# A convolution chain: the 64-channel gather stage's corner sums moved to TensorE, and PSUM banks dealt out anew in the 256-channel stages

## The chip, the cores and the metric

One core of a Trainium2 chip runs the whole program. The metric is the device time of one execution in microseconds (us), median of several runs. Differences of up to about 0.2% (some 13 us) can't be told from no change.

## The reference

The input is x of shape 2 x 256 x 64 x 64 in float32. Four layers follow each other. The first is group norm and self-attention with four heads over 4096 pixels, the second adds a position term, and the last two are built on deformable convolution. The core of both is a bilinear gather: nine taps for each pixel, four corners for each tap, each corner a row of channels read at a computed place and weighted.

```python
out = gather(y0, x0) * (wy0 * wx0)[:, None] + gather(y0, x0 + 1) * (wy0 * wx1)[:, None] + gather(y0 + 1, x0) * (wy1 * wx0)[:, None] + gather(y0 + 1, x0 + 1) * (wy1 * wx1)[:, None]
...
samp = _bilinear(h, y, x) * mask[:, None]                      # 64 channels
out = jnp.einsum('bckhw,ock->bohw', samp, w2.reshape(w2.shape[0], w2.shape[1], 9))
...
h = jax.nn.relu(_bn(h, bn2_g, bn2_b, bn2_m, bn2_v))
h = _bn(_conv1x1(h, w3), bn3_g, bn3_b, bn3_m, bn3_v)
return jax.nn.relu(h + x)
```

The 64-channel form (third layer) runs once for each of the two images. The 256-channel form (fourth layer) has two such convolutions in a row (`layer` 0 and 1), so it runs four times.

## The kernel before

Every engine has its own instruction list, written out by hand, and meets the others through semaphores. All five lists pass through common barriers (`arrived`, `go_...`), so the program is a row of stages that do not overlap. For each image b the stages are: load and norm, attention, projection, the table of corners and the offsets for 64 channels, the corner weights and indices, **the 64-channel gather stage**, then twice: norm, table and offsets for 256 channels, indices, **the 256-channel gather stage**. Tensors named `arena` in the profile are slices of one large SBUF tensor.

**The 64-channel gather stage** works on NT = 32 tiles of 128 pixels.
- POOL (GpSimd) copies the nine indices of a tile into `IS2` (L596) and issues nine indirect DMAs (L601), one for each tap. Each brings 128 rows of 4 x 64 floats from the corner table into `G2[p]`, of which there are two. It waits for `g2_free` ahead of a tile.
- DVE (VectorE) copies the tile's 36 weights into `WS2` (L1556), waits for the nine gathers, multiplies all 2304 values by their weights in place (L1562), adds corners 0 and 1 to corners 2 and 3 (L1566, 1152 values, then `g2_free`), adds the two halves (L1572, 576 values) into `SM2`, and later adds the tile's result into X (L1581, twice).
- PE (TensorE) transposes `SM2` in five pieces into PSUM (L877), waits until ACT has copied them out, multiplies with w2 (L883), waits for ACT's relu, and multiplies with w3 (L891).
- ACT (ScalarE) copies the transposed pieces (L1109) and makes `H2` (L1112).

The loop over tiles is a hardware loop (`Fori`) of two tiles on each engine.

**A 256-channel gather stage** goes through 72 steps j, which are 8 pixel chunks g of 512 pixels times 9 taps k. For each step POOL issues four indirect DMAs of 128 x 1024 floats (L637) into a ring of 16 slots, and may go on when DVE has finished a slot's earlier content (`samp_ready`). ACT scales corner 0 into PSUM (L1165), DVE adds corners 1 to 3 (L1654), four times each; the last sum goes to `SAMP[j % 2]`. PE transposes it (L935, eight instructions), ACT copies it out of PSUM into `ST[j % 2]` (L1175), and PE multiplies it with the tap's weights (L946). The order on PE is written out: step j's transposes, and behind them the products of step j - 1:

```python
transposes(0)
for j in range(1, KK * NCH):
    pe.wait_ge(st_ready, CH)
    pe.sem_inc(st_ready, -CH)
    transposes(j)
    tap(j - 1)
```

PSUM has eight banks. In this stage banks 0 and 1 hold the running sums, banks 2 and 3 the transposed samples (one set, so `st_ready` is waited for ahead of each step's transposes), and banks 4 to 7 the products of two chunks in turn. After nine taps a chunk's products are moved out, by ACT in layer 0 (L1181) and by DVE in layer 1 (L1640).

## Time and profile before

| what | value |
|---|---|
| median of 3 runs | 6753.62 us (6746.07 to 6754.57) |
| the profiled execution: its own time | 6745.44 us |
| the profiled execution: span from first to last instruction | 6743.7 us |
| mean granted TensorE clock | 0.89 of full speed |
| busy share: PE, DVE, ACT, POOL | 80%, 74%, 51%, 30% |

The busy shares are means over stages with different limits, so they say little about one stage. Attention takes the largest part of the span and the change does not touch it. The two 64-channel gather stages run from about 1785 to 2257 us and from about 5147 to 5618 us. The four 256-channel gather stages take about 381 to 389 us each.

### The profile page before, as it was taken

The numbers are of one execution on the slowest core, as the hardware profiler recorded it, in microseconds if no ns is written. First come the engines' busy times: TensorE is split into PE (matmuls) and PEld (weight loads), VectorE is DVE, ScalarE is ACT, GpSimd is POOL, SyncE is SP. The second block draws the span as 40 slices with busy tenths as digits, with TensorE's granted clock in tenths as the row PEclk, the third lists the DMA queues.
The fourth block names the chain that finished last, engine by engine and source line by source line (L and its number), as shares of the span: only waits on it lengthen the run. The fifth ranks groups of instructions, "written<-read, shape, count | busy, mean of one in ns | idle before, by whom it ended". The sixth has DMA issues, their size and how long they took to land. (4 is left out here: it accounts for less than half of the span.)

```text
span 6743.7 us, 126038 instructions
## 1 busy us (share of the span) xinstructions
PE 5420.3 (80%) x38156; PEld 3711.4 (55%) x38156; DVE 4984.1 (74%) x12163; ACT 3472.3 (51%) x6593; POOL 2022.6 (30%) x2338
## 2 busy tenths in 40 slices
PE   5999989998533679878869999899984336798798
PEld 3777757776322444454437777577752225444544
DVE  4999979995333479759959998799953334797698
ACT  3888868884100135415538888688841001354254
POOL 0000000000377247427600000000003772573375
PEclk9999999999655789989989999999996557899899
DMA  2000000000222479759910000000002224797699
GB/s 67 3 3 3 3 21 3 4 3 28 61 82 82 117 269 409 291 192 410 388 47 3 3 3 3 21 3 4 3 28 66 82 83 121 289 409 271 213 410 359
DMA packets 369615, 819.33 MB, mean 121 GB/s; under 512 B 109347, under 2 KB 196710, under 8 KB 368387
## 3 DMA queue, kind: packets, MB, share of 16 engines
q0 software_dynamic: 193536, 679.59, 26.4%
q1 hardware_dynamic: 175874, 137.17, 7.3%
q8 instruction: 110, 1.80, 0.1%
q14 instruction: 95, 0.77, 0.0%
HBM read 709.75 MB, written 94.26 MB: 119 GB/s over the span
## 5 line engine op out<-in xcount | busy, mean ns | idle before, releaser
L1476 DVE TENSOR_SCALAR_CACHE_REDUCE arena<-ps 128x512 f32<-128x512 f32 x2048 | 1395.3, 682 | 89.1 <-DVEq L1475 87.0
L1496 DVE TENSOR_TENSOR arena<-ps,arena 128x512 f16<-128x512 f32 x2048 | 1404.7, 686 | 32.5 <-DVEq L1495 22.1
L637 POOL DMA_INDIRECT arena<-corners,arena x1152 | 1090.1, 946 | 985.4 <-POOLq L628 595.1
L767 PEld LDWEIGHTS ps<-arena 128*128 128x128 f16 x16384 | 1056.9, 97 | 553.2 <-issue 241.5
L1031 ACT ACTIVATE arena<-arena 128x1024 f32<-128x1024 f32 x1024 | 1175.6, 1148 | 323.0 <-ACTq L1029 323.0
L1038 ACT ACTIVATE arena<-ps 128x512 f16<-128x512 f32 x2048 | 1186.5, 592 | 236.7 <-ACTq L1037 221.4
L752 PE MATMUL ps<-arena 128*128 128x512 f16 x4096 | 1224.0, 381 | 85.3 <-PEq L750 83.0
L767 PE MATMUL ps<-arena 128*128 x16384 | 1248.9, 219 | 14.2 <-PEq L763 12.8
L781 PE MATMUL ps<-ident_s,arena 128*128 128x128 f32 x8192 | 1244.8, 274 | 0.6 <-issue 0.6
L1165 ACT ACTIVATE ps<-arena 128x256 f32<-128x256 f32 x1152 | 549.0, 478 | 1016.2 <-DMA arena<-corners,arena 985.3
L1654 DVE SCALAR_TENSOR_TENSOR ps<-arena,ps 128x256 f32<-128x256 f32 x2304 | 958.0, 484 | 130.8 <-DVEq L1648 82.4
L946 PE MATMUL ps<-arena 128*128 128x512 f32 x2304 | 1053.6, 601 | 0.0
L559 POOL TENSOR_TENSOR arena<-arena 128x64 f32<-128x64 f32 x256 | 81.9, 320 | 2800.7 <-POOLq L558 2800.7
L781 PEld LDWEIGHTS ps<-ident_s,arena 128*128 128x128 f32 x8192 | 863.7, 141 | 3.2 <-issue 0.8
L601 POOL DMA_INDIRECT arena<-corners,arena x576 | 690.1, 1198 | 209.2 <-issue 155.4
L946 PEld LDWEIGHTS ps<-arena 128*128 128x128 f32 x2304 | 422.9, 194 | 426.5 <-issue 426.5
L935 PE MATMUL ps<-ident_s,arena 128*128 128x128 f32 x2304 | 410.5, 291 | 251.4 <-DVE arena L1654 221.1
L935 PEld LDWEIGHTS ps<-ident_s,arena 128*128 128x128 f32 x2304 | 257.3, 142 | 527.8 <-DVE arena L1654 336.4
L1562 DVE TENSOR_TENSOR arena<-arena 128x2304 f32<-128x2304 f32 x64 | 163.7, 2558 | 517.2 <-DMA arena<-corners,arena 517.2
L877 PE MATMUL ps<-ident_s,arena 128*128 128x128 f32 x320 | 83.3, 426 | 531.0 <-PEq L875 531.0
L1654 DVE SCALAR_TENSOR_TENSOR arena<-arena,ps 128x256 f32<-128x256 f32 x1152 | 499.1, 475 | 0.0
L752 PEld LDWEIGHTS ps<-arena 128*128 (+1 forms) x4096 | 373.4, 98 | 190.8 <-issue 167.5
(131 smaller groups left out, 4281.1 us busy)
## 6 DMA issues: line engine op xcount, KB each, us to landing
corners<-arena SPq DMA_DIRECT2D x256, 256.0 KB, 3.9
arena<-corners,arena POOLq DMA_INDIRECT x1728, 9.7
arena<-arena SPq DMA_DIRECT2D x192, 64.0 KB, 1.9
arena<-in_wd SPq DMA_DIRECT2D x4, 2304.0 KB, 8.2
X<-in_x SPq DMA_DIRECT2D x2, 4096.0 KB, 12.5
attn_scratch<-arena SPq DMA_DIRECT2D x256, 32.0 KB, 1.5
arena<-attn_scratch SPq DMA_DIRECT2D x16, 512.0 KB
corners<-arena SPq DMA_DIRECT2D x128, 64.0 KB, 2.2
```

Of the source, the lines that this page charges most:

```text
L601: pool.indirect_dma_start(G2[p][:, k, :], None, table64, bass.IndirectOffsetOnAxis(ap=IS2[p][:, k:k + 1], axis=0)).then_inc(g2_ready[p], 16)
L637: pool.indirect_dma_start(G3[slot].rearrange("p a c -> p (a c)"), None, table256, bass.IndirectOffsetOnAxis(ap=IDX3[:, 4 * g + t, k:k + 1] ...
L752: last = mm(ps[:, g % 2, :], qs.rearrange("p a n -> p (a n)")[:, bass.ds(t * 128 + h * PIX, 128)], KA.rearrange("p a n -> p (a n)")[:, bas ...
L767: last = mm(ps[:, 6 + p, 0:2 * D], part[:, g % 4, k * 128:(k + 1) * 128], V[:, bass.ds(j * NHEAD + 2 * pair + h, 1), :, :].rearrange("p o ...
L781: last = tr(ps[:, 2 + g % 4, k * 128:(k + 1) * 128], S[p][:, (4 * g + k) * 128:(4 * g + k + 1) * 128], ident_s[:, :])
L935: last = tr(ps[:, 2 + half, t * 128:(t + 1) * 128], SAMP[j % 2][:, t, half * 128:(half + 1) * 128], ident_s[:, :])
L946: last = mm(ps[:, 4 + 2 * (g % 2) + oh, :], WD[:, k, half, oh * 128:(oh + 1) * 128], ST[j % 2][:, half, :], start=(k == 0 and half == 0), ...
L1031: af(S[p][:, at], S[p][:, at], ACT.Exp, bias=nmx[p], accum_out=rs[p][:, i:i + 1]).then_inc(prob_ready, 1)
L1038: af(P1[:, g % 4, :], ps[:, 2 + g % 4, :], ACT.Copy).then_inc(p1_ready, 1)
L1476: v.tensor_scalar(S[p][:, g * CHUNK:(g + 1) * CHUNK], ps[:, g % 2, :], float(D) ** -0.5 / QK_SCALE ** 2, -3.0e38, ALU.mult, ALU.max, accum ...
L1496: v.tensor_tensor(P2[:, g % 4, :], ps[:, 2 + g % 4, :], P1[:, g % 4, :], ALU.subtract).then_inc(p2_ready, 1)
L1654: v.scalar_tensor_tensor(SAMP[j % 2][:, t, :] if corner == 3 else acc, G3[4 * (j % 4) + t][:, corner, :], W4_3[:, 4 * g + t, k, corner:cor ...
```

## The change

**In the 64-channel stage:**
- `G2` has three buffers in place of two. The index copy and `IS2` are gone, and the indirect DMAs read `IDX2` directly.
- DVE's weights go to a corner of PSUM bank 5 in place of an SBUF tile. One multiply writes `PR2`, of which there are two, in the order corner, tap, channel. Both additions are gone.
- PE forms the sums: for each of five 128-column pieces of `PR2` four fp32 matrix products with the identity, one for each corner, add up in PSUM. The product's stationary operand is the slice of `PR2`, so the result comes out transposed. These 20 products stand where five transposes stood (a 64-column remainder included). The zero fill of `SM2` by POOL (L576) is gone with it.
- The order on PE is `summed(t)`, then `mixed(t - 1)` with the products of w2 and w3. ACT copies tile t + 1's sums ahead of tile t's relu. DVE multiplies tiles 0 and 1, and then runs tile t's multiply ahead of tile t - 2's addition into X.
- The semaphore `weighted` counts DVE's multiplies. POOL waits for it from the fourth tile on, PE ahead of each tile. All loops of this stage are written out.

**In the 256-channel stages:** step j's transposes go to banks 2 and 3 or 4 and 5 in turn, the products of every chunk to banks 6 and 7. PE waits for `st_ready` behind the next step's transposes, and at each chunk but the first, ahead of the first tap, for the chunk before to be moved out (`out_half`).

```diff
-        IS2 = [bot.f32(KK, dt=I32) for _ in range(2)]
-        WS2 = [bot.f32(KK * 4) for _ in range(2)]
-        A2 = bot.f32(KK, 2 * CB)
-        SM2 = [bot.f32(5 * 128) for _ in range(2)]
+        G2 = [bot.f32(KK, 4 * CB) for _ in range(3)]
+        PR2 = [bot.f32(4, KK * CB) for _ in range(2)]
...
-                for p in range(2):
-                    pool.memset(SM2[p], 0.0).then_inc(pool_step, 1)
...
-                with pool.Fori(0, NT // 2) as t2:
-                    for p in range(2):
-
-                        pool.wait_ge(g2_free, 1)
-                        pool.sem_inc(g2_free, -1)
-                        pool.tensor_copy(IS2[p], IDX2[:, bass.ds(2 * t2 + p, 1), :]
-                                                                 .rearrange("p a k -> p (a k)")).then_inc(pool_step, 1)
...
-                        for k in range(KK):
-                            pool.indirect_dma_start(G2[p][:, k, :], None, table64,
-                                                        bass.IndirectOffsetOnAxis(ap=IS2[p][:, k:k + 1], axis=0)).then_inc(g2_ready[p], 16)
+                for t in range(NT):
+                    if t >= 3:
+                        pool.wait_ge(weighted, b * NT + t - 2)
+                    for k in range(KK):
+                        pool.indirect_dma_start(G2[t % 3][:, k, :], None, table64,
+                                                bass.IndirectOffsetOnAxis(ap=IDX2[:, t, k:k + 1], axis=0)).then_inc(g2_ready[t % 3], 16)
...
-                with pe.Fori(0, NT // 2) as t2:
-                    for p in range(2):
-                        pe.wait_ge(sm_ready, 1)
-                        pe.sem_inc(sm_ready, -1)
-                        for i in range(5):
-                            last = tr(psf[:, i * 128:(i + 1) * 128], SM2[p][:, i * 128:(i + 1) * 128],
-                                      ident_s[:, :])
...
+                def summed(t):
+
+                    pe.wait_ge(weighted, b * NT + t + 1)
+                    for i in range(5):
+                        rows = 128 if i < 4 else CB
+                        for q in range(4):
+                            last = mm(ps[0:rows, 6 * (t % 2) + i // 4, (i % 4) * 128:(i % 4 + 1) * 128],
+                                      PR2[t % 2][:, q, i * 128:i * 128 + rows], ident_s[:, :],
+                                      start=(q == 0), stop=(q == 3))
+                    last.then_inc(smt_ps, 1)
+
+                def mixed(t):
+
+                    p = t % 2
+                    pe.wait_ge(smt_ready, 2)
+                    pe.sem_inc(smt_ready, -2)
+                    for i in range(5):
+                        rows = 128 if i < 4 else CB
+                        last = mm(ps[0:CB, 2, 0:128], w2_s[0:rows, i, :], SMT2[p][0:rows, i, :],
+                                  start=(i == 0), stop=(i == 4))
+                    last.then_inc(d_ready, 1)
+                    pe.wait_ge(h2_ready, 1)
+                    pe.sem_inc(h2_ready, -1)
+                    pe.wait_ge(e_free, 1)
+                    pe.sem_inc(e_free, -1)
+                    for oh in range(CH):
+                        last = mm(ps[:, 3 + p, oh * 128:(oh + 1) * 128], w3_s[:, oh * 128:(oh + 1) * 128],
+                                  H2[p], start=True, stop=True)
+                    last.then_inc(e_ready, 1)
+
+                summed(0)
+                for t in range(1, NT):
+                    summed(t)
+                    mixed(t - 1)
+                mixed(NT - 1)
...
-                                last = tr(ps[:, 2 + half, t * 128:(t + 1) * 128],
+                                last = tr(ps[:, 2 + 2 * (j % 2) + half, t * 128:(t + 1) * 128],
...
                         g, k = divmod(j, KK)
-                        if k == 0 and g >= 2:
-                            pe.wait_ge(out_half, CH * (g - 1))
+                        pe.wait_ge(st_ready, CH)
+                        pe.sem_inc(st_ready, -CH)
+                        if k == 0 and g >= 1:
+                            pe.wait_ge(out_half, CH * g)
                         for oh in range(CH):
                             for half in range(CH):
-                                last = mm(ps[:, 4 + 2 * (g % 2) + oh, :],
+                                last = mm(ps[:, 6 + oh, :],
...
                     transposes(0)
                     for j in range(1, KK * NCH):
-                        pe.wait_ge(st_ready, CH)
-                        pe.sem_inc(st_ready, -CH)
                         transposes(j)
                         tap(j - 1)
-                    pe.wait_ge(st_ready, CH)
-                    pe.sem_inc(st_ready, -CH)
                     tap(KK * NCH - 1)
...
-                with act.Fori(0, NT // 2) as t2:
-                    for p in range(2):
-                        act.wait_ge(smt_ps, 1)
-                        act.sem_inc(smt_ps, -1)
-                        act.sem_inc(sm_free, 1)
-                        af(SMT2[p].rearrange("p a b -> p (a b)"), psf[:, 0:5 * 128], ACT.Copy).then_inc(smt_ready, 1)
-                        act.wait_ge(d_ready, 1)
...
+
+                    act.wait_ge(smt_ps, b * NT + t + 1)
+                    af(SMT2[t % 2][:, 0:4, :].rearrange("p a b -> p (a b)"), ps[:, 6 * (t % 2), :],
+                       ACT.Copy).then_inc(smt_ready, 1)
+                    af(SMT2[t % 2][0:CB, 4, :], ps[0:CB, 6 * (t % 2) + 1, 0:128], ACT.Copy).then_inc(smt_ready, 1)
+
+                staged2(0)
+                for t in range(NT):
+                    if t + 1 < NT:
+                        staged2(t + 1)
+                    act.wait_ge(d_ready, 1)
+                    act.sem_inc(d_ready, -1)
+                    af(H2[t % 2], ps[0:CB, 2, 0:128], ACT.Relu, scale=bnf[:, 2:3], bias=bnf[:, 3:4]).then_inc(h2_ready, 1)
...
-                            af(ST[j % 2][:, half, :], ps[:, 2 + half, :], ACT.Copy).then_inc(st_ready, 1)
+                            af(ST[j % 2][:, half, :], ps[:, 2 + 2 * (j % 2) + half, :], ACT.Copy).then_inc(st_ready, 1)
...
-                            af(OUT[:, oh, chunk(g)], ps[:, 4 + 2 * (g % 2) + oh, :], ACT.Identity,
+                            af(OUT[:, oh, chunk(g)], ps[:, 6 + oh, :], ACT.Identity,
...
-                def sample(t, turn, p):
-
-                    v.tensor_copy(WS2[p], W4_2.rearrange("p a k c -> p (a k c)")[:, bass.ds(t * KK * 4, KK * 4)]).then_inc(dve_step, 1)
+                def weigh(t):
+
+                    w = ps[:, 5, (t % 2) * KK * 4:(t % 2 + 1) * KK * 4]
+                    v.tensor_copy(w, W4_2[:, t, :, :].rearrange("p k c -> p (k c)")).then_inc(dve_step, 1)
...
-                    dve.wait_ge(g2_ready[p], (b * (NT // 2) + turn + 1) * 16 * KK)
-                    dve.sem_inc(gathers_seen, 1)
-                    corner4 = G2[p].rearrange("p k (q c) -> p (k q) c", q=4)
-                    v.tensor_tensor(corner4, corner4, WS2[p].unsqueeze(2).to_broadcast([128, KK * 4, CB]),
-                                         ALU.mult).then_inc(dve_step, 1)
-                    dve.wait_ge(dve_step, 1)
-                    dve.sem_inc(dve_step, -1)
-                    v.tensor_tensor(A2, G2[p][:, :, 0:2 * CB], G2[p][:, :, 2 * CB:4 * CB], ALU.add).then_inc(dve_step, 1)
...
-                    dve.sem_inc(g2_free, 1)
...
-                    v.tensor_tensor(SM2[p][:, 0:KK * CB].rearrange("p (k c) -> p k c", k=KK),
-                                        A2[:, :, 0:CB], A2[:, :, CB:2 * CB], ALU.add).then_inc(sm_ready, 1)
+                    uses = b * ((NT + 2 - t % 3) // 3) + t // 3 + 1
+                    dve.wait_ge(g2_ready[t % 3], uses * 16 * KK)
+                    if t >= 2:
+                        dve.wait_ge(smt_ps, b * NT + t - 1)
+                    v.tensor_tensor(PR2[t % 2].rearrange("p q (k c) -> p k q c", k=KK),
+                                    G2[t % 3].rearrange("p k (q c) -> p k q c", q=4),
+                                    w.rearrange("p (k q) -> p k q", q=4).unsqueeze(3).to_broadcast([128, KK, 4, CB]),
+                                    ALU.mult).then_inc(weighted, 1)
+
+                def residual(t):
+
+                    p = t % 2
                     dve.wait_ge(e_ready, 1)
                     dve.sem_inc(e_ready, -1)
...
-                    last.then_inc(dve_step, 1)
-                    dve.wait_ge(dve_step, 1)
-                    dve.sem_inc(dve_step, -1)
-                    dve.sem_inc(e_free, 1)
-                sample(0, 0, 0)
-                with dve.Fori(0, NT // 2 - 1) as t2:
-                    for p in range(2):
-                        sample(2 * t2 + 1 + p, t2 + p, 1 - p)
-                        residual(2 * t2 + p, p)
-                sample(NT - 1, NT // 2 - 1, 1)
-                for p in range(2):
-                    residual(NT - 2 + p, p)
+                    last.then_inc(e_free, 1)
+
+                weigh(0)
+                weigh(1)
+                for t in range(2, NT):
+                    weigh(t)
+                    residual(t - 2)
+                residual(NT - 2)
+                residual(NT - 1)
```

Three places in the order of instructions. The first is POOL's list in the 64-channel stage. `corners64` is the corner table in HBM, and the rows before are the body of the hardware loop, two tiles:

```order
L591 UNCONDITIONAL_BRANCH [waits pool_step,go_pool]
L596 ISA [waits g2_free]
L596 COPY arena<-arena 128x9
L601 DMA arena<-corners64,arena 128x256 [waits pool_step]
L601 DMA arena<-corners64,arena 128x256 x8
L596 ISA [waits g2_free]
L596 COPY arena<-arena 128x9
L601 DMA arena<-corners64,arena 128x256 [waits pool_step]
L601 DMA arena<-corners64,arena 128x256 x8
L591 REGISTER_ALU
L591 COMPARE_AND_BRANCH
```

```order
L584 DMA arena<-corners64,arena 128x256 [waits pool_step,go_pool]
L584 DMA arena<-corners64,arena 128x256 x26
L584 DMA arena<-corners64,arena 128x256 [waits weighted]
L584 DMA arena<-corners64,arena 128x256 x8
L584 DMA arena<-corners64,arena 128x256 [waits weighted]
L584 DMA arena<-corners64,arena 128x256 x8
```

The copy is gone and three tiles' gathers are issued ahead of the first wait, which is for `weighted`.

The second is PE's list at the start of the same stage (before: the first half of the loop's body; after: tiles 0 and 1). In names, `w2_s` and `w3_s` are the weights, and a row that names `ident_s` is a transpose before and a product with the identity after:

```order
L872 UNCONDITIONAL_BRANCH [waits go_pe]
L877 MATMUL ps<-ident_s,arena 128x128 [waits sm_ready]
L877 MATMUL ps<-ident_s,arena 128x128 x4
L883 MATMUL ps<-arena,w2_s 64x128 [waits smt_ready]
L883 MATMUL ps<-arena,w2_s 64x128 x4
L891 MATMUL ps<-arena,w3_s 128x128 [waits h2_ready,e_free]
L891 MATMUL ps<-arena,w3_s 128x128
```

```order
L861 MATMUL ps<-ident_s,arena 128x128 [waits go_pe,weighted]
L861 MATMUL ps<-ident_s,arena 128x128 x15
L861 MATMUL ps<-ident_s,arena 64x128 x4
L861 MATMUL ps<-ident_s,arena 128x128 [waits weighted]
L861 MATMUL ps<-ident_s,arena 128x128 x15
L861 MATMUL ps<-ident_s,arena 64x128 x4
L873 MATMUL ps<-arena,w2_s 64x128 [waits smt_ready]
L873 MATMUL ps<-arena,w2_s 64x128 x4
L881 MATMUL ps<-arena,w3_s 128x128 [waits h2_ready,e_free]
L881 MATMUL ps<-arena,w3_s 128x128
L861 MATMUL ps<-ident_s,arena 128x128 [waits weighted]
L861 MATMUL ps<-ident_s,arena 128x128 x15
```

Five transposes became 20 products, and the next tile's products now stand between a tile's sums and its use of ACT's copy.

The third is PE's list in a 256-channel stage, from the transposes of step j = 1 to the first tap:

```order
L935 MATMUL ps<-ident_s,arena 128x128 [waits st_ready,samp_ready]
L935 MATMUL ps<-ident_s,arena 128x128
L935 MATMUL ps<-ident_s,arena 128x128 [waits samp_ready]
L935 MATMUL ps<-ident_s,arena 128x128
L935 MATMUL ps<-ident_s,arena 128x128 [waits samp_ready]
L935 MATMUL ps<-ident_s,arena 128x128
L935 MATMUL ps<-ident_s,arena 128x128 [waits samp_ready]
L935 MATMUL ps<-ident_s,arena 128x128
L946 MATMUL ps<-arena 128x512 x4
L935 MATMUL ps<-ident_s,arena 128x128 [waits st_ready,samp_ready]
```

```order
L931 MATMUL ps<-ident_s,arena 128x128 [waits samp_ready]
L931 MATMUL ps<-ident_s,arena 128x128
L931 MATMUL ps<-ident_s,arena 128x128 [waits samp_ready]
L931 MATMUL ps<-ident_s,arena 128x128
L931 MATMUL ps<-ident_s,arena 128x128 [waits samp_ready]
L931 MATMUL ps<-ident_s,arena 128x128
L931 MATMUL ps<-ident_s,arena 128x128 [waits samp_ready]
L931 MATMUL ps<-ident_s,arena 128x128
L944 MATMUL ps<-arena 128x512 [waits st_ready]
L944 MATMUL ps<-arena 128x512 x3
```

The wait for `st_ready` moved from the first transpose of a step to the first tap behind it.

## Rows read from the trace of the kernel before

**Rows 1.** The page's head: the span.

```profile
span 6743.7 us, 126038 instructions
```

**Rows 2.** Busy time of each stretch: the first image's 64- and 256-channel gather stages.

```profile
core 0: us, PE busy (x) PEld busy (x) DVE busy (x) ACT busy (x) POOL busy (x), PEclk, DMA share, GB/s
1786.00:2244.00 458.00, 150.56 (x589) 119.32 (x589) 166.89 (x185) 35.94 (x62) 351.65 (x319) 0.50 0.29 82
...
2425.00:2806.00 381.00, 332.96 (x1124) 161.83 (x1125) 347.37 (x857) 207.32 (x441) 271.77 (x288) 0.97 1.00 397
```

**Rows 3.** Timeline of one 64-channel tile: start, length, instruction, idle before.

```profile
1900.09 2.56 DVE L1562 TENSOR_TENSOR arena<-arena 128x2304 f32<-128x2304 f32 x1 [7.67 <-DMA arena<-corners,arena]
1900.46 3.01 POOL L601 DMA_INDIRECT arena<-corners,arena  x1 [0.30 <-issue]
1902.80 1.36 DVE L1566 TENSOR_TENSOR arena<-arena 128x1152 f32<-128x1152 f32 x1
1903.78 1.20 POOL L601 DMA_INDIRECT arena<-corners,arena  x1 [0.30 <-issue]
1904.51 0.76 DVE L1572 TENSOR_TENSOR arena<-arena 128x576 f32<-128x576 f32 x1 [0.35 <-DVEq L1571]
1905.18 0.60 DVE L1581 SCALAR_TENSOR_TENSOR X<-ps,bn3s,X 128x128 f32 x2
1905.28 0.94 POOL L601 DMA_INDIRECT arena<-corners,arena  x1 [0.30 <-issue]
...
1907.76 2.37 PE L883 MATMUL ps<-arena,w_s 128*64 128x128 f32 x10 [1.05 <-PEq L881]
...
1911.01 1.19 PE L891 MATMUL ps<-arena,w_s 64*128 64x128 f32 x4 [0.88 <-PEq L889]
...
1912.48 0.20 POOL L596 COPY arena<-arena 128x9 int32 x1
1913.51 0.97 POOL L601 DMA_INDIRECT arena<-corners,arena  x1 [0.83 <-POOLq L599]
```

**Rows 4.** The multiply's line, first image: count, shortest, median, longest, first and last start.

```profile
L1562 DVE TENSOR_TENSOR arena<-arena x32: 2557/2559/2560, 1799.8 to 2243.9; 128x2304 f32<-128x2304 f32 x32
```

**Rows 5.** The gather lines of both stages, over the whole span.

```profile
L601 POOL DMA_INDIRECT arena<-corners,arena x576: 942/946/3087, 1786.6 to 5601.6; - x192
...
L637 POOL DMA_INDIRECT arena<-corners,arena x1152: 939/946/1015, 2424.7 to 6713.3; - x192
```

**Rows 6.** The transposes' line in the 64-channel stage.

```profile
L877 PE MATMUL ps<-ident_s,arena x320: 417/421/450, 1805.1 to 5610.7; 128*128 128x128 f32 x160
```

**Rows 7.** Timeline, 256-channel layer 0, a chunk's end.

```profile
2488.37 1.27 ACT L1181 ACTIVATE arena<-ps,vec_s 128x512 f32<-128x512 f32 x2
...
2488.70 0.60 PE L935 MATMUL ps<-ident_s,arena 128*128 128x128 f32 x4
...
2490.40 3.60 PE L946 MATMUL ps<-arena 128*128 128x512 f32 x8
```

**Rows 8.** Windows that differ in the granted clock (third column from the end).

```profile
2441.00:2446.00 5.00, 4.52 (x11) 2.54 (x12) 4.53 (x12) 2.46 (x6) 3.77 (x4) 0.50 1.03 412
2447.00:2452.00 5.00, 5.00 (x19) 2.56 (x19) 4.71 (x13) 2.52 (x7) 3.78 (x4) 1.00 1.04 411
1755.00:1768.00 13.00, 10.58 (x32) 6.91 (x30) 5.57 (x14) 0.00 (x0) 0.00 (x0) 0.50 0.38 76
```

**Rows 9.** The zero fill ahead of the offset stage.

```profile
1702.36 0.63 POOL L576 MEMSET arena<- 128x640 f32 x1 [0.15 <-POOLq L578]
```

**Rows 10.** The 64-channel stage's last addition into X.

```profile
2256.57 0.61 DVE L1581 SCALAR_TENSOR_TENSOR X<-ps,bn3s,X 128x128 f32<-128x128 f32 x2 [6.56 <-DVEq L1578]
```

**Rows 11.** Who waited behind the wait for st_ready (L956), whole span.

```profile
  PE ps L935: 29.8, 34
```

**Rows 12.** Timeline, 256-channel layer 1, a chunk's end.

```profile
3044.85 0.75 DVE L1640 SCALAR_TENSOR_TENSOR arena<-ps,vec_s,X 128x512 f32<-128x512 f32 x1 [0.75 <-PE ps L946]
...
3048.52 4.78 PE L946 MATMUL ps<-arena 128*128 128x512 f32 x8
```

More of the change, by code:

```diff
@@ L145, in program @@
         IDX2 = bot.f32(NT, KK, dt=I32)
-        G2 = [bot.f32(KK, 4 * CB) for _ in range(2)]
-        IS2 = [bot.f32(KK, dt=I32) for _ in range(2)]
-        WS2 = [bot.f32(KK * 4) for _ in range(2)]
-        A2 = bot.f32(KK, 2 * CB)
-        SM2 = [bot.f32(5 * 128) for _ in range(2)]
+        G2 = [bot.f32(KK, 4 * CB) for _ in range(3)]
+        PR2 = [bot.f32(4, KK * CB) for _ in range(2)]
         SMT2 = [bot.f32(5, 128) for _ in range(2)]
@@ L242, in program @@
         mask_ready = sem("mask_ready")
-        g2_ready0 = sem("g2_ready0")
-        g2_ready1 = sem("g2_ready1")
-        g2_free = sem("g2_free")
-        sm_ready = sem("sm_ready")
-        sm_free = sem("sm_free")
+        g2_ready = [sem(f"g2_ready{i}") for i in range(3)]
+        weighted = sem("weighted")
         smt_ps = sem("smt_ps")
@@ L871, in _ @@
                 pe.sem_inc(go_pe, -1)
-                with pe.Fori(0, NT // 2) as t2:
-                    for p in range(2):
-                        pe.wait_ge(sm_ready, 1)
-                        pe.sem_inc(sm_ready, -1)
-                        for i in range(5):
-                            last = tr(psf[:, i * 128:(i + 1) * 128], SM2[p][:, i * 128:(i + 1) * 128],
-                                      ident_s[:, :])
-                        last.then_inc(smt_ps, 1)
-                        pe.wait_ge(smt_ready, 1)
-                        pe.sem_inc(smt_ready, -1)
-                        for i in range(5):
-                            last = mm(ps[0:CB, 2, 0:128], w2_s[:, i, :], SMT2[p][:, i, :],
-                                      start=(i == 0), stop=(i == 4))
-                        last.then_inc(d_ready, 1)
-                        pe.wait_ge(h2_ready, 1)
-                        pe.sem_inc(h2_ready, -1)
-                        pe.wait_ge(e_free, 1)
-                        pe.sem_inc(e_free, -1)
-                        for oh in range(CH):
-                            last = mm(ps[:, 3 + p, oh * 128:(oh + 1) * 128], w3_s[:, oh * 128:(oh + 1) * 128],
-                                      H2[p], start=True, stop=True)
-                        last.then_inc(e_ready, 1)
@@ L1103, in _, with staged2 @@
                 act.sem_inc(go_act, -1)
[L1104 to L1112 removed]
+                def staged2(t):
+                    act.wait_ge(smt_ps, b * NT + t + 1)
[9 more added lines that the diff above has]
+                    af(H2[t % 2], ps[0:CB, 2, 0:128], ACT.Relu, scale=bnf[:, 2:3], bias=bnf[:, 3:4]).then_inc(h2_ready, 1)
                 act.drain().then_inc(arrived, 1)
@@ L1577, in residual @@
+                def residual(t):
+                    p = t % 2
                     dve.wait_ge(e_ready, 1)
                     dve.sem_inc(e_ready, -1)
-                    at = bass.ds(t * 128, 128)
+                    at = slice(t * 128, (t + 1) * 128)
                     for oh in range(CH):
@@ L1639, in output @@
                             dve.wait_ge((o_half, mm_done)[oh], (g + 1, KK * (g + 1))[oh])
-                            v.scalar_tensor_tensor(OUT[:, oh, chunk(g)], ps[:, 4 + 2 * (g % 2) + oh, :],
+                            v.scalar_tensor_tensor(OUT[:, oh, chunk(g)], ps[:, 6 + oh, :],
                                                    vec_s[:, B2, oh:oh + 1], X[:, oh, chunk(g)],
```

14 lines of the change are left out of this document (removed).

## The prediction

> **What bounds the kernel now.** The page's head gives a span of 6743.7 us [rows 1]; the execution's own time is 6745.4, 1.7 above it. This execution lies 8.2 below the median of the runs (6753.6). I make the sum against 6745.4 and add 8 at the end.
>
> I read the busy time by stretch first, since barriers keep the stages apart. In the 64-channel gather stage POOL is busy 351.65 of 458 us. PE is busy 150.56 at a granted clock of 0.50, DVE 166.89, and the DMA engines are used at 0.29 [rows 2]. In the 256-channel stage PE (332.96 of 381) and DVE (347.37) look fuller than POOL, but the DMA share is 1.00 at 397 GB/s [rows 2].
>
> The timeline of one 64-channel tile comes next [rows 3]. POOL's longest pause is 0.83 us; all others are the 0.30 between two gathers. DVE waits 7.67 us for the gathers. So POOL sets the pace there: the multiply starts 32 times, from 1799.8 to 2243.9 [rows 4], which is 444.1 / 31 = 14.33 us for a tile. A tile on POOL adds up so. Nine gathers of 0.946 [rows 5] and a gap of 0.30 make 11.25. The copy takes 0.20, and the pause behind it is 0.83 in place of 0.30, so together 0.73. One gather takes 3.01 and the next 1.20 in place of 0.95 [rows 3], which is 2.06 and 0.25. The sum is 14.29, against 14.33 measured. The long gather begins inside DVE's multiply and ends 0.8 after it, and the 1.20 one lies over the first addition.
>
> **The 64-channel stage, part by part.**
>
> *POOL.* The copy goes: -0.73 for each tile. The two additions go, and with them the stretched 1.20: -0.25. The multiply stays and is as large as before, but it now reads one tensor from SBUF and the other, the weights, from PSUM. No row has this very form. The nearest is DVE's work in the 256-channel stages, one input in SBUF and one in PSUM, on DVE 347 of 381 us [rows 2]; under it none of 1152 gathers took more than 1.015 us [rows 5]. I take that the 2.06 goes too, with 2.06 that stays as the other bound. The new wait for `weighted` costs nothing: tile t needs the multiply of tile t - 3, which ends about 6 us after that tile's last gather was issued, when two tiles (22.5 us) are still queued ahead of it. The pace becomes 11.25 us.
>
> The Trainium skill (SBUF — State Buffer, "SBUF: two separate sides") says that a VectorE operation with two SBUF inputs holds a port pair which GpSimd shares, exclusively and for the whole instruction. By that rule the multiply with one SBUF input holds nothing and the 2.06 goes. The trace agrees as far as the 3.01 us gather goes.
>
> *DVE.* A multiply of 2.56 [rows 3] (some 0.05 more for a PSUM operand, an estimate), the 0.2 weight copy and the addition into X of 0.60 make 3.4 of 11.25 us. It doesn't bind.
>
> *PE.* This is where the new work lands. A fp32 product is recorded as two matmuls: the five with w2 stand as ten [rows 3]. The 20 products are 40 records. At the granted clock of 0.50 (1.2 GHz) ten records of L883 take 2.37 and four of L891 1.19 [rows 3], each time with one record's run-out of 0.42 [rows 6] at the end. The pace is therefore (2.37 - 0.42) / 9 = 0.22 with 64 weight columns and (1.19 - 0.42) / 3 = 0.26 with 128. Forty records take 39 x 0.22 + 0.42 = 9.0 us at least and 39 x 0.26 + 0.42 = 10.6 at most. I take 10.4, since 32 of the 40 have 128 columns. Behind them come 2.37, a pause of 0.88 for ACT's relu, 1.19 [rows 3], and 0.2 for small gaps: **15.0 us at the half clock** (13.6 at least). At the full clock (2.4 GHz) the busy parts halve: four transposes took 0.60 [rows 7] where five take 1.30 at half. That gives 5.2 + 1.2 + 0.9 + 0.6 + 0.2 = **8.1 us**.
>
> So the clock decides whether PE stays under POOL's 11.25. Now it rests at 0.50 because PE is busy a third of the time. Two places of this trace speak to what follows. In the 256-channel stage PE starts cold at 2441 with fp32 work on 128 x 128 weights: 4.52 of 5 us busy at 0.50, and from 2447 on 1.00 [rows 8]. At the end of the offset stage it is busy 10.58 of 13 us, with weights of 64 x 81 and 81 x 128 and short moving operands, and stays at 0.50 all the time [rows 8]. The new products fill the array (128 x 128), and at the half clock they would come in 10 us bursts, so they resemble the first. If each burst begins cold and the clock rises after 5 us, 19 records are done by then, the other 21 take 21 x 0.13 = 2.7, and the rest 2.9: 10.6 us, still under 11.25. If PE did not fit, it would have no pause left, which is what keeps the clock up. I take 11.25 for the stage.
>
> *ACT* has two copies of 512 and 128 columns and the relu, under 2 us.
>
> *Both ends.* At the start the first gather need not wait for the copy: -1.2 (one copy and its wait). The fill of `SM2`, two of 0.63 [rows 9] between a longer one and the barrier, of which about 0.85 stuck out behind DVE: -0.85. At the end, the last multiply starts at 2243.9 [rows 4] and the stage's last instruction ends at 2257.2 [rows 10], 13.3 later. Afterwards behind it stand the multiply 2.7, 20 products, then the small products of tile 30 and of tile 31, since PE's order puts tile 30's behind tile 31's sums, and an addition: 2.7 + 5.2 + 2.7 + 2.7 + 1.3 = 14.6 at the full clock, 2.7 + 10.4 + 4.5 + 4.5 + 1.3 = 23.4 at half. I take +4, between +1 and +10.
>
> *Sum for one image:* 31 x (14.33 - 11.25) = 95.5, + 1.2 + 0.85 - 4 = 93.5. Two images: **-187 us**.
>
> **The 256-channel stages.** All cost terms are weighed against DMA. 288 gathers of 512 KB are 151 MB, at 397 GB/s [rows 2] 380 us of the 381. The wait for `st_ready` held PE back 34 times for 29.8 us in the whole span [rows 11]. ACT gives it behind its products for the next step, which wait for gathers, and the second half of a step's transposes waits for the same gathers through DVE. Moving it behind the transposes lets PE begin earlier and finish no earlier. Bounds: a gain of 30 at most, nothing if DMA covers it, and I take nothing. The new wait for `out_half` stands ahead of a chunk's first tap, and queued behind it are that tap and the next step's transposes, for which ACT and at last DVE and the ring's slots would wait. In layer 0 ACT moves a chunk out from 2488.37 to 2489.64 and the tap starts at 2490.40 [rows 7]: 0.76 us spare. In layer 1 DVE is done at 3045.60 and the tap starts at 3048.52 [rows 12]. So it costs nothing; with the cover gone it would be at most 28 times 1.3, or 36 us. After the last gather has landed the order on PE is the same as before.
>
> **Forecast.** 6745.4 - 187 = 6558 for an execution like the profiled one, + 8 = 6566 at the median's level; I write 6565. With the last tile's tail at +1 to +10 and a pace up to 11.4 in place of 11.25 (+9), the forecast's own range is 6558 to 6590. Chance 0.76.
>
> **The rivals.**
> 1. *PE becomes the bound in part.* The clock falls in the pauses and comes back late, so that PE needs more than 11.25 in many tiles. For it: the clock stayed low at 81% busy [rows 8]. Against it: PE in such a state has no pauses left. At a pace of 12.3: 62 x 1.05 = 65 more, 6631. Chance 0.10. The Trainium skill (TensorE: Matmul & The Clock Gate, "HAM oscillation — how this bites in real kernels") describes a kernel whose short bursts between waits each begin at the lower clock. By it the bursts here would start at 0.50, which is the 10.6 us worked out above; no row of before has this pattern at full load.
> 2. *PE never leaves the half clock* (the other side). The products then take 13.6 to 15.0 a tile, in place of 14.33. At 15.0: 62 x 0.67 = +42, ends +16: 6811. At 13.6: 62 x 0.73 = -45, ends +16: 6725. It decides for slower from a pace of about 14.1. For it: 81% busy without a rise at 1755 to 1768 [rows 8]. Against it: the rise at 2446. Chance 0.07, half of it slower.
> 3. *The multiply still holds POOL.* Then 2.06 stays: 13.31. 62 x 1.02 = 63, ends +4 in sum: 6695. The form differs from the row only in the operation. Chance 0.04.
> 4. *A 256-channel stage pays for its banks* by up to 36 us: 6600. Chance 0.03.
>
> **How the numbers follow.** The range 6545 to 6632 holds the forecast, rival 4 and half of rival 1; its lower end takes in a part of the 30 us. Differences within 0.2% (13 us) can't be told from none. Faster: 0.76 + 0.10 + 0.04 + 0.03 and a part of rival 2, 0.94. Same: 0.02. Slower: 0.04.
>
> **What the profile would show.** If right: multiplies 11.25 us apart, no gather over about 1.02 us, POOL busy 9 x 0.95 of it, PE's clock in the stage between 0.7 and 1.0, the 256-channel stages at 381 and 389 us as before. A gather of 3 us in each tile would mean rival 3. A clock of 0.50 with PE busy over 90% and POOL waiting for `weighted` would mean rival 2. A wait of L944 on `out_half` with a DMA share under 1.00 would mean rival 4. The forecast falls if the cost of a product or the clock is other than I took it.

## The result and the profile after

The two kernels were run in turn on one chip, eight times each.

| | before | after |
|---|---|---|
| median of 8 runs, us | 6748.82 (6746.07 to 6758.27) | 6565.20 (6548.13 to 6572.27) |
| ratio, 95% interval | | 0.9722 (0.9712 to 0.9733) |
| profiled execution, us (span) | 6745.44 (6743.7) | 6566.81 (6564.2) |
| mean granted clock | 0.890 | 0.932 |
| first multiply of the 64-channel stage, image 0 | 1799.8 | 1797.7 |
| pace of a tile, us | 14.33 | 11.25 |
| last multiply to the last addition's end, us, image 0 | 13.25 | 17.24 |

The new multiply's line, image 0 (columns as in [rows 4]):

```profile
L1561 DVE TENSOR_TENSOR arena<-arena,ps x32: 2553/2555/2555, 1797.7 to 2146.4; 128x2304 f32<-128x2304 f32 x32
```

The pace is (2146.4 - 1797.7) / 31 = 11.25 us (image 1: 14.31 before, 11.25 now). The gather lines of the two stages, over the whole span, answer to [rows 5]:

```profile
L584 POOL DMA_INDIRECT arena<-corners,arena x576: 942/946/1232, 1784.7 to 5416.8; - x192
...
L620 POOL DMA_INDIRECT arena<-corners,arena x1152: 939/946/1015, 2330.9 to 6533.7; - x192
```

No gather is held for 3 us any more. One tile on the timeline, beside [rows 3] (start, length, instruction, idle before it):

```profile
1898.94 2.56 DVE L1561 TENSOR_TENSOR arena<-arena,ps 128x2304 f32<-128x2304 f32 x1 [8.12 <-DMA arena<-corners,arena]
...
1899.91 0.95 POOL L584 DMA_INDIRECT arena<-corners,arena  x1 [0.31 <-issue]
1901.16 0.95 POOL L584 DMA_INDIRECT arena<-corners,arena  x1 [0.30 <-issue]
...
1901.55 6.49 PE L861 MATMUL ps<-ident_s,arena 128*128 128x128 f32 x40 [1.13 <-DVE arena L1561]
...
1907.87 1.40 PE L873 MATMUL ps<-arena,w_s 128*64 128x128 f32 x10
...
1910.15 0.68 PE L881 MATMUL ps<-arena,w_s 64*128 64x128 f32 x4 [0.89 <-PEq L879]
1910.15 2.55 DVE L1561 TENSOR_TENSOR arena<-arena,ps 128x2304 f32<-128x2304 f32 x1 [8.04 <-DMA arena<-corners,arena]
```

Gathers of 0.95 start inside the multiply and keep their length. POOL pauses 0.30 between any two, and DVE waits 8 us for them, so POOL still sets the pace. PE needs 9.28 us for this burst (1901.55 to 1910.83) and waits 1.9 for the next multiply.

Both gather stages of image 0 by stretch (columns as in [rows 2]), and a stretch inside the 64-channel stage:

```profile
1785.00:2163.00 378.00, 273.82 (x1728) 251.29 (x1728) 101.21 (x125) 38.56 (x96) 272.18 (x288) 0.79 0.35 101
2331.00:2712.00 381.00, 331.29 (x1125) 163.72 (x1126) 346.81 (x858) 207.26 (x442) 271.96 (x288) 0.97 1.00 397
1820.00:2120.00 300.00, 225.49 (x1432) 207.02 (x1431) 85.84 (x108) 31.79 (x79) 226.91 (x241) 0.80 0.37 106
```

The first went from 458 us to 378, PE's clock in it from 0.50 to 0.79. The second reads as before: 381 us, DMA share 1.00, 397 GB/s. PE's clock inside one burst, in windows of 1 us (the third column from the end, as in [rows 8]):

```profile
1902.50:1903.50 1.00, 1.00 (x6) 1.00 (x6) 0.00 (x0) 0.00 (x0) 0.86 (x1) 0.50 0.48 135
...
1904.50:1905.50 1.00, 1.00 (x7) 1.00 (x7) 0.00 (x0) 0.00 (x0) 0.69 (x2) 0.50 0.34 82
1905.50:1906.50 1.00, 1.00 (x9) 1.00 (x9) 0.00 (x0) 0.00 (x0) 0.69 (x2) 0.85 0.20 78
1906.50:1907.50 1.00, 1.00 (x10) 0.88 (x9) 0.00 (x0) 0.00 (x0) 0.69 (x2) 1.00 0.43 131
```

The burst that began at 1901.55 falls to 1.2 GHz after about 1 us and is back at 2.4 GHz some 3 us later. The bursts are not alike, though. Two that follow each other show both ends:

```profile
1957.77 7.73 PE L861 MATMUL ps<-ident_s,arena 128*128 128x128 f32 x40 [1.96 <-DVE arena L1561]
...
1969.02 4.86 PE L861 MATMUL ps<-ident_s,arena 128*128 128x128 f32 x40 [0.73 <-DVE arena L1561]
```

```profile
1957.00:1963.40 6.40, 5.63 (x26) 5.64 (x27) 1.34 (x4) 0.00 (x0) 4.83 (x6) 0.50 0.37 108
...
1968.30:1976.60 8.30, 6.70 (x54) 6.07 (x54) 1.29 (x4) 1.21 (x3) 6.17 (x8) 1.00 0.36 102
```

The first of them begins at 1.2 GHz and stays there for over 5 us, the second runs at 2.4 GHz throughout. A mean clock of 0.80 between two levels, 0.50 and 1.00, means that 40% of the time passed at the lower one, so 4.5 of a tile's 11.25 us. The Trainium skill (TensorE: Matmul & The Clock Gate, "HAM oscillation — how this bites in real kernels") tells of bursts between waits that each run at the lower clock. The trace agrees in part: some bursts begin at it, and others meet it late or not at all.

A chunk's end in 256-channel layer 0 answers to [rows 7]:

```profile
2394.56 1.27 ACT L1180 ACTIVATE arena<-ps,vec_s 128x512 f32<-128x512 f32 x2
...
2396.58 3.60 PE L944 MATMUL ps<-arena 128*128 128x512 f32 x8
```

ACT has moved the chunk out at 2395.83 and the tap starts 0.75 later: 0.76 before. In this stage PE now waits for DVE alone (what waited, what for, us, times, longest), where [rows 11] showed a hold behind `st_ready`:

```profile
PE ps L931 <- DVE arena L1642: 61.1, 71, 20.9
```

**Where the 178.6 us of the profiled pair went.** The first gather of each of the four 256-channel stages starts 93.8, 93.9, 179.9 and 179.2 earlier than before (2424.7, 2980.9, 5784.2 and 6339.6 then; 2330.9, 2887.0, 5604.3 and 6160.4 now). So image 0's 64-channel stage gives 93.8, and the two layers behind it add nothing. Image 1's first multiply starts 90.2 earlier, where 93.9 and some 2 more were due: about 6 us are lost in stages that the change does not touch. The last experiment comes back to this.

### The profile page after: what moved, and what is told of

It is laid out like the page before. It is cut to its first block and busy times, and to the rows that moved or that the text cites. A ratio compares the mean times of both kernels' runs of the same rounds, so it can differ in the third digit from the quotient of the medians.

```text
span 6564.2 us, 129046 instructions
## 1 busy us (share of the span) xinstructions
PE 5662.1 (86%) x40396; PEld 3978.0 (61%) x40396; DVE 4842.9 (74%) x12035; ACT 3474.3 (53%) x6657; POOL 1862.0 (28%) x2270
## 5 line engine op out<-in xcount | busy, mean ns | idle before, releaser
L620 POOL DMA_INDIRECT arena<-corners,arena x1152 | 1090.0, 946 | 985.0 <-POOLq L611 596.0
L764 PE MATMUL ps<-ident_s,arena 128*128 128x128 f32 x8192 | 1244.9, 274 | 0.6 <-issue 0.6
L584 POOL DMA_INDIRECT arena<-corners,arena x576 | 544.9, 946 | 339.4 <-issue 174.8
L931 PE MATMUL ps<-ident_s,arena 128*128 128x128 f32 x2304 | 408.5, 290 | 256.1 <-DVE arena L1642 255.9
L861 PE MATMUL ps<-ident_s,arena 128*128 128x128 f32 (+1 forms) x2560 | 423.6, 341 | 178.2 <-DVE arena L1561 178.2
L1561 DVE TENSOR_TENSOR arena<-arena,ps 128x2304 f32<-128x2304 f32 x64 | 163.5, 2554 | 529.8 <-DMA arena<-corners,arena 529.8
L861 PEld LDWEIGHTS ps<-ident_s,arena 128*128 128x128 f32 (+1 forms) x2560 | 400.5, 242 | 198.1 <-DVE arena L1561 190.4
```

What stands on the lines that cost most here:

```text
L620: pool.indirect_dma_start(G3[slot].rearrange("p a c -> p (a c)"), None, table256, bass.IndirectOffsetOnAxis(ap=IDX3[:, 4 * g + t, k:k + 1] ...
L764: last = tr(ps[:, 2 + g % 4, k * 128:(k + 1) * 128], S[p][:, (4 * g + k) * 128:(4 * g + k + 1) * 128], ident_s[:, :])
L861: last = mm(ps[0:rows, 6 * (t % 2) + i // 4, (i % 4) * 128:(i % 4 + 1) * 128], PR2[t % 2][:, q, i * 128:i * 128 + rows], ident_s[:, :], st ...
L931: last = tr(ps[:, 2 + 2 * (j % 2) + half, t * 128:(t + 1) * 128], SAMP[j % 2][:, t, half * 128:(half + 1) * 128], ident_s[:, :])
```

## The experiments

Experiments 1 to 4 ran beside the kernel before at 6745.23 us (9 runs, 6742.42 to 6755.33), 5 to 7 beside it at 6744.33 (9 runs, 6740.52 to 6753.73). In the comparison of the two kernels it stood at 6748.82, so a difference between an experiment and the kernel after is good to some 4 us. The experiments start from the kernel after unless said otherwise.

**1. The weights back in SBUF.** Everything else stays as after, so the multiply again has two inputs in SBUF.

```diff
+        WS2 = bot.f32(2 * KK * 4)
-                    w = ps[:, 5, (t % 2) * KK * 4:(t % 2 + 1) * KK * 4]
+                    w = WS2[:, (t % 2) * KK * 4:(t % 2 + 1) * KK * 4]
```

> The changed kernel, but the 36 weights of a tile are copied to SBUF and not to PSUM, so that the 2304-value multiply again reads two tensors from SBUF. Theory (the multiply's second SBUF operand held GpSimd): a gather of about 3 us comes back in each tile, the pace goes from 11.25 to 13.3 us, the time up by 62 x 2.06 = 128 us, to about 6693 us. Rival (the stretched gathers came from the additions or from the number of DVE instructions, not from where the weights lie): pace 11.25, time about 6565 us.

Measured: 6653.79 us (4 runs, 6651.40 to 6656.92), ratio 0.9864 (0.9849 to 0.9879). One tile of it:

```profile
1898.44 0.95 POOL L585 DMA_INDIRECT arena<-corners,arena  x1 [0.30 <-issue]
1898.69 2.56 DVE L1562 TENSOR_TENSOR arena<-arena 128x2304 f32<-128x2304 f32 x1 [9.29 <-DMA arena<-corners,arena]
1899.69 2.37 POOL L585 DMA_INDIRECT arena<-corners,arena  x1 [0.30 <-issue]
...
1901.68 0.39 DVE L1555 COPY arena<-arena 128x36 f32<-128x36 f32 x1
1902.37 0.95 POOL L585 DMA_INDIRECT arena<-corners,arena  x1 [0.30 <-issue]
```

The hold is back, so the place of 36 weights decides it. But it costs 1.42 a tile (2.37 against 0.95), not 2.06. The first gather was already under way when the multiply began and isn't held. The second starts 1.00 us into the multiply and ends at 1902.06, 0.81 after the multiply's end (1901.25). Before, the gather started 0.37 into it and ended 0.82 after it. So a held gather lasts what is left of the operation when it starts, and 0.81 more (1.56 + 0.81 = 2.37); its price is that, less the 0.95 that it takes anyway. The sum fits: 62 x 1.44 (12.69 - 11.25) = 89, and the kernel is 88.6 slower than after. The Trainium skill (SBUF — State Buffer, "SBUF: two separate sides") says that the shared port pair goes to whichever of the two starts first, for the whole instruction, and that the other blocks. The trace agrees on who is held: the gather that came first runs its 0.95, the later one waits. DVE's weight copy, which begins while the held gather still runs, ends with it (at 1902.07, and the gather at 1902.06) and takes 0.39 where 0.18 was its time in the kernel before, so the hold may go both ways; that was not tried.

**2. Only the weights in PSUM.** The kernel before with this one edit; copies, both additions and the transposes stay.

```diff
-        WS2 = [bot.f32(KK * 4) for _ in range(2)]
+        WS2 = [ps[:, 5, i * KK * 4:(i + 1) * KK * 4] for i in range(2)]
```

> The kernel before with one edit: the weights of the 64-channel stage lie in PSUM bank 5. Both additions, the index copy and the transposes stay. Theory: the 3.01 us gather is gone (-2.06 a tile). The additions still read two tensors from SBUF, and a gather that starts inside the first one ends about 0.8 us behind it, which is up to 0.95 more than the 0.25 of before. Pace 12.3 to 13.2 us in place of 14.33, time 6621 to 6681 us. Rival (where the weights lie does not matter): about 6749 us.

Measured: 6667.06 us (4 runs, 6661.20 to 6670.78), ratio 0.9881 (0.9866 to 0.9896). One tile:

```profile
1901.84 2.55 DVE L1562 TENSOR_TENSOR arena<-arena,ps 128x2304 f32<-128x2304 f32 x1 [6.77 <-DMA arena<-corners,arena]
1902.27 0.95 POOL L601 DMA_INDIRECT arena<-corners,arena  x1 [0.30 <-issue]
1903.52 0.94 POOL L601 DMA_INDIRECT arena<-corners,arena  x1 [0.30 <-issue]
1904.54 1.36 DVE L1566 TENSOR_TENSOR arena<-arena 128x1152 f32<-128x1152 f32 x1
1904.77 1.95 POOL L601 DMA_INDIRECT arena<-corners,arena  x1 [0.30 <-issue]
```

The 3.01 us gather is gone, but the gather that meets the first addition now takes 1.95 in place of 1.20: it ends 0.82 after that addition's end (1905.90). With the long hold ahead of it gone, a gather starts at another point of the addition. So a hold of 2.06 was traded for 0.75 more of another. The multiply's line gives the pace, (2202.6 - 1797.4) / 31 = 13.07:

```profile
L1562 DVE TENSOR_TENSOR arena<-arena,ps x32: 2553/2555/2556, 1797.4 to 2202.6; 128x2304 f32<-128x2304 f32 x32
```

62 x (14.33 - 13.07) = 78, and 78.2 was measured. The edit of one line gives 78 of the change's 183.6 us. PE's clock stays at 0.50 in the stage, as before (0.894 against 0.890 over the whole span), which shows that the clock is no part of this gain.

**3. The 256-channel part as before.** Two banks for transposes, four for results, and the waits where they stood.

```diff
-                                last = tr(ps[:, 2 + 2 * (j % 2) + half, t * 128:(t + 1) * 128],
+                                last = tr(ps[:, 2 + half, t * 128:(t + 1) * 128],
...
-                                last = mm(ps[:, 6 + oh, :],
+                                last = mm(ps[:, 4 + 2 * (g % 2) + oh, :],
```

> The changed kernel with the 256-channel stages as they were: one set of banks for the transposes, two for the products, the wait for st_ready ahead of the transposes. Theory (DMA sets the pace of these stages): the four stages stay at 381 and 389 us, time within 6 us of 6565. Rival A (the second set of transposed samples gave part of the gain): up to 30 us slower, 6595. Rival B (the single set of product banks costs something): faster by up to 36 us, 6529.

Measured: 6562.19 us (5 runs, 6558.27 to 6564.36), ratio 0.9727 (0.9714 to 0.9741), beside 0.9722 (0.9712 to 0.9733) for after. The 256-channel stage:

```profile
2331.00:2712.00 381.00, 336.11 (x1137) 163.38 (x1138) 349.59 (x864) 208.82 (x444) 269.11 (x285) 0.98 1.00 396
```

The DMA engines are full with either dealing of the banks. Banks and waits together are worth nothing that these runs can tell; they were not tried one by one.

**4. Two gather buffers in place of three.** POOL then needs the multiply of tile t - 2.

```diff
-        G2 = [bot.f32(KK, 4 * CB) for _ in range(3)]
+        G2 = [bot.f32(KK, 4 * CB) for _ in range(2)]
-                    if t >= 3:
-                        pool.wait_ge(weighted, b * NT + t - 2)
+                    if t >= 2:
+                        pool.wait_ge(weighted, b * NT + t - 1)
```

> The changed kernel with two gather buffers G2 in place of three; POOL waits from the third tile on for the multiply of tile t - 2. Theory: that multiply ends about 5.4 us after its tile's last gather was issued, and the next tile's nine gathers take 11.25 us, so POOL never waits. Pace 11.25, time about 6565 us. Rival (the third buffer is needed): POOL waits for weighted, at 1 us a tile 62 us more, 6627.

Measured: 6559.59 us (5 runs, 6558.36 to 6563.58), ratio 0.9726 (0.9712 to 0.9739). The multiply's line:

```profile
L1561 DVE TENSOR_TENSOR arena<-arena,ps x32: 2553/2555/2555, 1804.2 to 2153.0; 128x2304 f32<-128x2304 f32 x32
```

Again 11.25. The third buffer is worth nothing at this pace.

**5. Each corner sum's products twice.** 80 records a tile in place of 40; the second four start the sum anew, so the result is the same.

```diff
-                        for q in range(4):
+                        for q in (0, 1, 2, 3, 0, 1, 2, 3):
```

> The changed kernel with every corner product done twice: the four products of a piece are run, and then run again from start, which writes the same sums. PE has 80 records a tile in place of 40. In the changed kernel 40 records took 6.4 to 6.5 us, a mix of both clock levels. Theory (a PE that does not fit has no pause left, which keeps the clock at 2.4 GHz): 80 x 0.13 = 10.4 for the records, 1.4 + 0.9 + 0.7 for the rest, 0.3 for gaps, so a pace of about 13.7 us, POOL waits for weighted, granted clock near 1.0 in the stage, time 6565 + 62 x 2.45 = 6717 us. Rival (PE stays at 1.2 GHz under this kind of work): 80 x 0.26 + 4.6 = 25.4 us a tile, time about 7440 us.

Measured: 6613.75 us (4 runs, 6609.28 to 6617.09), ratio 0.9803 (0.9788 to 0.9818). The stretch inside the stage, to be read beside the same stretch of after:

```profile
1820.00:2120.00 300.00, 277.90 (x2346) 262.28 (x2345) 84.32 (x101) 30.13 (x75) 226.89 (x241) 1.00 0.37 106
```

PE is busy 93% of the time and its clock is 1.00, where after had 0.80 at 75%. One tile on PE:

```profile
1910.72 9.30 PE L861 MATMUL ps<-ident_s,arena 128*128 128x128 f32 x80
...
1913.42 2.55 DVE L1561 TENSOR_TENSOR arena<-arena,ps 128x2304 f32<-128x2304 f32 x1 [1.63 <-DMA arena<-corners,arena]
...
1919.86 1.40 PE L873 MATMUL ps<-arena,w_s 128*64 128x128 f32 x10
...
1922.74 3.50 PE L861 MATMUL ps<-ident_s,arena 128*128 128x128 f32 x29
```

PE goes on without a pause and needs 12.02 a tile (1910.72 to 1922.74); DVE's idle ahead of the multiply shrinks from 8 us to 1.63. A record at the full clock takes 9.30 / 80 = 0.116 us. The multiplies run from 1800.2 to 2164.4, 11.75 a tile on average: up to 1923.96 they come every 11.25 us, while PE falls behind, and after that every 12.02, as DVE now waits for PE's results. POOL does not wait: in the whole span it stood behind `weighted` twice, for 0.6 us together, although the expectation had it wait. That is 62 x 0.50 = 31 more, and the end of a stage is 9.4 us longer (2164.4 to 2191.04, 26.6 against 17.2): 31 + 19 = 50, and 48.6 was measured. The theory that PE, once it is the bound, keeps its clock is borne out. The time forecast for it, 6717, was 103 too high: a tile was put at 13.7 and takes 12.02, of which 1.1 lies in the records (10.4 against 9.30) and 0.6 in the rest (3.3 against 2.72).

**6. The index copy back.** Nine indices of a tile are copied ahead of its gathers, as before.

```diff
+                    pool.tensor_copy(IS2[t % 3], IDX2[:, t, :]).then_inc(pool_step, 1)
+                    pool.wait_ge(pool_step, 1)
+                    pool.sem_inc(pool_step, -1)
```

> The changed kernel with POOL's copy of a tile's nine indices ahead of its gathers. Theory (POOL sets the pace): 0.73 us more for each tile, pace 11.98, and 1.2 at the start: 62 x 0.73 + 2.4 = 48 us, time about 6613. Rival (another engine or the landing of the gathers sets the pace, so that the copy is hidden): about 6565 us.

Measured: 6606.82 us (4 runs, 6605.46 to 6609.24), ratio 0.9796 (0.9781 to 0.9811). POOL's rows at a tile's end:

```profile
1909.88 0.95 POOL L588 DMA_INDIRECT arena<-corners,arena  x1 [0.30 <-issue]
1910.83 0.21 POOL L584 COPY arena<-arena 128x9 int32<-128x9 int32 x1
1911.86 0.97 POOL L588 DMA_INDIRECT arena<-corners,arena  x1 [0.83 <-POOLq L586]
```

The copy costs 0.21, and 0.83 in place of 0.30 behind it. The multiplies go from 1792.5 to 2165.1, 12.02 apart: 0.77 more than after, 62 x 0.77 = 48 for the kernel, and 42 more than after was measured.

**7. The gathers ahead of the barrier, and the last two tiles in another order.** POOL starts a gather stage as soon as the indices are there (`idx_ready`), and passes the barrier later, ahead of the fourth tile (in a 256-channel stage ahead of step 4). PE runs tile 30's small products ahead of tile 31's sums, and ACT follows that order.

```diff
-                pool.wait_ge(go_pool, 1)
-                pool.sem_inc(go_pool, -1)
+                pool.wait_ge(idx_ready, 1)
+                pool.sem_inc(idx_ready, -1)
...
-                for t in range(1, NT):
+                for t in range(1, NT - 1):
                     summed(t)
                     mixed(t - 1)
+                mixed(NT - 2)
+                summed(NT - 1)
                 mixed(NT - 1)
...
+                dve.sem_inc(idx_ready, 1)
```

> The changed kernel with two edits meant to shorten it. POOL issues the first three tiles' gathers of the 64-channel stage, and the first 16 of a 256-channel stage, as soon as DVE has the indices, ahead of the barrier behind the corner weights. And at the end of the 64-channel stage PE runs tile 30's small products ahead of tile 31's sums. Theory: the weights take DVE some 5 us after the indices, which a 256-channel stage gains in full as DMA sets its pace: 4 x 5 = 20; a 64-channel stage gains 5 less what DVE's two-input products hold the first gathers, so 2 x 2 to 5; the order at the end gives 2 x 2.9. Sum 30 to 36 us, time about 6532. Rival (compute behind the gathers sets the pace of a 256-channel stage, DVE at 5.06 us a step): only the rest, 10 to 16 us, about 6552.

Measured: 6530.20 us (5 runs, 6523.92 to 6535.06), ratio 0.9680 (0.9667 to 0.9693), faster than both kernels; its span is 6532.7. The start of the first 256-channel stage, after:

```profile
2325.48 0.31 DVE L1391 CAST arena<-arena 128x288 int32<-128x288 f32 x1
...
2329.00 0.67 DVE L1414 TENSOR_TENSOR arena<-arena 128x288 f32<-128x288 f32 x1
2330.94 1.00 POOL L620 DMA_INDIRECT arena<-corners,arena  x1 [148.80 <-POOLq L611]
```

and with the edit:

```profile
2318.03 0.31 DVE L1402 CAST arena<-arena 128x288 int32<-128x288 f32 x1
...
2319.19 0.67 DVE L1417 TENSOR_TENSOR arena<-arena 128x288 f32<-128x288 f32 x1
2319.35 1.27 POOL L627 DMA_INDIRECT arena<-corners,arena  x1 [144.00 <-POOLq L615]
2320.01 0.67 DVE L1420 TENSOR_TENSOR arena<-arena 128x288 f32<-128x288 f32 x1
2320.83 0.67 DVE L1423 TENSOR_TENSOR arena<-arena 128x288 f32<-128x288 f32 x1
2320.92 1.28 POOL L627 DMA_INDIRECT arena<-corners,arena  x1 [0.30 <-issue]
```

From the cast of the indices to the first gather it was 5.46 us and is 1.32, less 0.65 for two gathers that now meet DVE's weight products and are held. That is 3.5 for each of four stages. In the 64-channel stages the time from the cast to the first multiply falls from 20.00 to 14.78 in image 0 and from 19.70 to 14.85 in image 1, 10.1 in sum. The new order at the end gives 1.1 in image 0 and nothing in image 1 (17.25 and 17.29), not the 2.9 that I had worked out for each. In image 0, from the last multiply to the last addition it is 16.16 (2140.69 to 2156.85), against 17.24, because tile 30's small products, which PE now runs first, end at 2144.78 and hold back tile 31's sums, whose operand was there at 2143.24. Together 14.0 + 10.1 + 1.1 = 25.2 of the 31.5 us between the two spans. The rest lies in stages that the edit does not touch, so that the 6532 expected was met in part by luck.

How much such stages vary shows at one point that all these kernels reach with the same code behind them, the cast of the 64-channel indices of image 0: it starts at 1777.72 in after, 1774.22 in experiment 3, 1784.28 in 4, 1780.20 in 5 and 1772.24 in 6. What moves it was not tried.

## Why the prediction held, and where its terms were off

The forecast was 6565, and 6565.2 was measured; the mechanism is the one forecast. It agrees to the microsecond by luck. At the level of the profiled execution I had 6558, and 6566.8 came; I had then added 8 for the profiled execution's place below the median, and it was 3.4 below the median of the eight runs shown with the result. The loss forecast was 187; it is 178.6 between the two profiled executions and 183.6 between the medians.

- **POOL's pace, 11.25:** right, 31 x 3.08 in image 0 and 31 x 3.05 in image 1. (Nine times 0.946 + 0.30 is 11.21 and not 11.25; the starts of two gathers lie 1.25 apart, and nine of that make 11.25.) Its three parts are not prices of their own, though. The copy, -0.73 a tile, measured 0.77 (experiment 6). The multiply's hold, -2.06, measured 1.42 in the kernel after (experiment 1), and its removal gave only 1.26 in the kernel before, with the additions still there (experiment 2). The additions, -0.25, would have cost 1.00 once the multiply was out of the way. Only the sum was safe, since it goes down to nine gathers with nothing between them. This is the step of my working that failed: I took the length of a held gather as the price of the operation, and it is the price of the moment at which the gather starts.
- **The multiply with one operand in PSUM holds nothing:** right; no gather takes over 1.23 us, and the 1.23 is the stage's first, which was as long before (1786.61). The 1.02 that I had named as the sign left that one out.
- **PE under POOL:** right that it fits. The burst that begins at the half clock takes 10.52 us (1957.77 to 1968.29), against 10.6 forecast for such a one, and the burst wholly at the full clock 7.65 (1969.02 to 1976.67), against 8.1. A record at the full clock takes 0.12 (experiment 5: 0.116), not 0.13. I had given the half clock 5 us of every burst; it takes from nothing to over 5, and 4.5 of a tile's 11.25 on average. The first rival, a PE that binds in part, did not come; experiment 5 shows what that state is: clock 1.00 and 12.02 us for twice the products. The second rival, a clock that stays at 0.50, did not come either: it is 0.79 over the stage.
- **The ends:** the first multiply of image 0 starts 2.1 earlier (1799.8 to 1797.7), against 1.2 + 0.85, but the agreement says little. From the cast of the indices to that multiply it is 20.81 us before and 20.00 now, so the copy at the start was worth 0.8, not 1.2. The other 1.2 lies ahead of the cast (1778.95 and 1777.72), a point that moves by more than that from kernel to kernel, so these runs don't show what the fill of `SM2` was worth. The end costs 17.24 - 13.25 = +4.0 in image 0 and 17.25 - 12.86 = +4.4 in image 1, against +4.
- **DVE** does not bind, as forecast; the 0.05 put on the multiply for its PSUM operand did not come (2.55 us, against 2.56).
- **The 256-channel stages at nothing:** right (experiment 3). The 29.8 us that PE spent behind `st_ready` were covered by DMA, and the fourth rival's 36 us did not come, as the 0.75 spare us at a chunk's end says.
- **The waits for `weighted`:** free, even with two buffers (experiment 4).
- **Not foreseen:** some 6 us of the gain are missing behind untouched stages of image 1. That is within what the same code varies between these kernels, and stays open.

## What to carry to other kernels

Where GpSimd issues the gathers that set the pace, look at the instruction under each stretched gather: moving one small operand of a VectorE operation from SBUF to PSUM took the hold away and was worth 78 us alone here. Such prices can't be added one by one, since removing one hold moves the next gather into another operation; count down to the bare pace (gathers and their gaps) and ask whether every holder goes. An engine with time to spare can take the displaced work, if its burst is priced at both clocks and still fits.

## What the hardware showed that I had not expected

- A gather that starts inside a VectorE operation with two SBUF inputs ends 0.81 to 0.82 us after that operation, alike under operations of 1.36 and of 2.56 us: it takes 2.37, 1.95 or 3.01 us as it happens to start later or earlier in them. Under the products of 0.67 us in experiment 7 it ends 0.70 to 0.76 after. In the traces of before and of experiments 1 and 2 the distance is 0.81 to 0.83 for every such gather between 1800 and 2200 us. One already under way when the operation begins keeps its 0.95.
- POOL's pace for a gather is the same 0.946 + 0.30 us for rows of 1 KB and of 4 KB. In the stage with the large rows the DMA engines fill (1.00), in the other they are used at 0.35.
- Twice the products made PE's clock rise from 0.80 to 1.00 in the stage, so the second 40 records of a tile cost 9.30 - 6.49 = 2.8 us.
- With the same work in every tile, 40 records took from 4.86 to 7.73 us in the bursts shown, as more or less of the burst fell into a stretch at the lower clock.
